# S x ahead of the values, value copies behind the exponentials, and both halves of the second convolution ahead of the first, in a graph convolution and attention kernel

## Chip, cores and metric

One Trainium2 chip, one core. The metric is the device time of one execution in microseconds (us). "Profiled execution" is the one execution of the kernel that the hardware profiler recorded; the rows below come from it.

## What is computed

64 graphs of 128 nodes with 256 features each (`x` 64x128x256, `adj` 64x128x128). A hypergraph convolution with residual and layer norm is followed by an attention with residual and layer norm:

```python
def hypergraph_conv(x, adj, W, b):
    H = (adj != 0).astype(x.dtype)
    w = adj.reshape(N, -1)[:, :C]                 # first row of adj
    xw = einsum('ncd,hd->nch', x, W)
    Dn = einsum('nce,ne->nc', H, w);  Dn = where(Dn > 0, 1 / Dn, 0)
    Be = H.sum(axis=1);               Be = where(Be > 0, 1 / Be, 0)
    m = Be[:, :, None] * einsum('nce,nch->neh', H, xw)
    return Dn[:, :, None] * einsum('nce,neh->nch', H, m) + b

h = relu(hypergraph_conv(x, adj, W1, b1))         # 256 -> 512
h = layer_norm(h, gamma, beta)
x = _layernorm(x + hypergraph_conv(h, adj, W2, b2) + x)   # 512 -> 256
q, k, v = x @ Wq.T + bq, x @ Wk.T + bk, x @ Wv.T + bv
p = adj * exp(q @ k.T);  p = p / p.sum(axis=2)
x = _layernorm(x + p @ v)
```

## The kernel before

The 64 graphs are worked on as 32 pairs (G = 2, index g). The convolution's two products with H are folded into one 128x128 matrix S per graph (`s_mat`), so that a convolution is a product with S and a product with a weight matrix. All matmuls with weights are made in three passes on halves (hi and lo) of the operands, `three_passes`, lines 300 to 302 for every one of them.

The loop has one iteration (a period) per pair, unrolled over a ring of four slots; five pairs are in flight at different stages. `p.back(n)` is the pair that came n iterations earlier. Each engine has its own `iteration(p)`, a list of steps written out by hand, and works it off strictly in that order; semaphores are the only link between engines. The order within these lists is what the change edits.

**TensorE** (`iteration`, from line 436; line of its matmuls in brackets): `sh` of pair back(2), g = 1 then 0 (S h, 371); `x1_transposed` of back(3) (390); `attention` of back(4) (433); `out2` of back(2), g = 1; `out1` of back(1), g = 1 then 0; `out2` of back(2), g = 0; `node_matrix` of p (341); `z_transposed` of back(3); `values` of back(3); `sx` of p (S x, 350); `scores` of back(3) (423). out1 is the first convolution's product with W1, out2 the second's with W2; z is x1 times the folded query and key weights. Each half of out2 has a PSUM bank of its own; out1's two banks are also those that attention writes.

**ScalarE (ACT)** makes the copies out of PSUM (hi halves, `copy_x1T`, `copy_zT`, `copy_values`), `relu` (526), `normalise_h` (h_norm, 533), `exponential` (581) and `normalise_y` (592). `copy_values` (572) writes `val`, of which column D holds the score bias, and stands last in the list; `normalise_h` of the next iteration comes right behind it.

**VectorE (DVE)** makes the lo halves, the two convolutions' ends (`first_conv` 757, `second_conv` 780), the statistics of three layer norms (`statistics` 724, one per half; `moments` 739 with eps added at 742), `shift_h` (765), `score_bias` (805), `normalise_x1` (789) and attention's end (816). Layer norm 1 (ln1) is that of h, ln2 that of x1, ln3 that of y.

**GpSimd (POOL)** raises variance plus eps to the power -1/2 (`rsqrt`, 925), for ln1, ln2 and ln3 in this order, and makes the edge weights, the residual, `pT` (adj times the exponentials, 987) and smaller terms. **SyncE** issues all loads and stores of the loop; its list is not touched.

The chain of layer norm 1 runs through four engines: `first_conv` (needs out1) - `relu` - `statistics`, `moments` - `rsqrt` - `shift_h` - `normalise_h` - `sh` of the next iteration.

Of the kernel before, what the change touches and what calls it, by code (L numbers as in the profile page):

```python
# [28 lines left out]
ALU = mybir.AluOpType  # L29
# [5 lines left out]
G = 2  # L35
# [35 lines left out]
def build(nc, x, adj, w1, b1, gamma, beta, w2, b2, wq_w, wq_b, wk_w, wk_b, wv_w, wv_b, out):  # L71
# [27 lines left out]
    with ExitStack() as ctx:  # L99
# [33 lines left out]
        zero_row = sb("zero_row", [P, G])  # L133

# [163 lines left out]
        def _(pe):  # L298
# [137 lines left out]
            def iteration(p):  # L436
                sh(p.back(2), 1)
                sh(p.back(2), 0)
                x1_transposed(p.back(3))
                attention(p.back(4))  # L440
                out2(p.back(2), 1)
                out1(p.back(1), 1)
                out1(p.back(1), 0)
                out2(p.back(2), 0)
                node_matrix(p)
                z_transposed(p.back(3))
                values(p.back(3))
# [6 lines left out]
            pe.wait_ge(consts_set, 4)  # L454
# [20 lines left out]
        def _(act):  # L475
# [91 lines left out]
            def copy_values(p):  # L567
                if p.exists():
                    wait(act, att_done, p.back(1).number + 1)
                    wait(act, val_done, p.number + 1)  # L570
                    for g in range(G):
                        last = act.activation(val[:, g, 0:D + 1], b_val[g][:, 0:D + 1], ACT.Copy)  # L572
                    last.then_inc(val_copied, 1)
# [22 lines left out]
            def iteration(p):  # L596
                normalise_h(p.back(2), 1)
                normalise_h(p.back(2), 0)
                exponential(p.back(4))
                split_sx(p.back(1))  # L600
                split_sh(p.back(2), 1)
                normalise_y(p.back(5))
                split_sh(p.back(2), 0)
                split_x1T(p.back(3))
                relu(p.back(1), 1)
                copy_x1T(p.back(3))
                relu(p.back(1), 0)
                copy_s(p)
                copy_zT(p.back(3))
                copy_values(p.back(3))  # L610
# [26 lines left out]
            copy_values(pair(PAIRS - 1))  # L637
# [4 lines left out]
        def _(dve):  # L642
# [33 lines left out]
            def split_wvT():  # L676
                dve.wait_ge(wvT_hi_ready, 1)
                dve.tensor_tensor(wvT_lo[:, :, 0:D], wvT[:, :, :],
                                  wvT_hi[:, :, 0:D].bitcast(F32), ALU.subtract).then_inc(wvT_lo_ready, 1)
                dve.wait_ge(wvT_hi_ready, 2)  # L680
                dve.tensor_tensor(wvT_lo[:, :, D:D + 1], wkb.unsqueeze(2), wvT_hi[:, :, D:D + 1].bitcast(F32),
                                  ALU.subtract).then_inc(wvT_lo_ready, 1)
                dve.wait_ge(consts_set, 4)
                for t in (wvT_hi, wvT_lo):
                    dve.tensor_copy(t[:, :, D + 1:D + 2], zero_row[:, :].unsqueeze(2)).then_inc(wvT_lo_ready, 1)
# [30 lines left out]
            ln1 = (h_relu, relu_done, ln1_stats, stats1, ln1_mv, mv1, ln1_ve, ve1, EPS, rstd1)  # L716
            ln2 = (u, u_ready, ln2_stats, stats2, ln2_mv, mv2, ln2_ve, ve2, EPS / 4, rstd2)
            ln3 = (y_pre, y_pre_ready, ln3_stats, stats3, ln3_mv, mv3, ln3_ve, ve3, EPS, shift3)
# [7 lines left out]
            def moments_can_start(p, ln):  # L726

                stats_done, taken = ln[3], ln[9]
                if p.exists():
                    wait(dve, taken, p.number)  # L730
                    for g in range(G):
                        wait(dve, stats_done[g], p.number + 1)

            def moments(p, ln):

                stats, mv, mv_done, ve, ve_done, eps = ln[2], ln[4], ln[5], ln[6], ln[7], ln[8]
# [134 lines left out]
            split_wvT()  # L871
            first_conv(pair(1), 1)
            second_conv(pair(0), 1)
# [3 lines left out]
            second_conv(pair(PAIRS - 1), 0)  # L877
# [16 lines left out]
        def _(pool):  # L894
# [6 lines left out]
            pool.memset(val[:, :, D + 1:D + 2], 1.0).then_inc(consts_set, 1)  # L901
# [20 lines left out]
            def rsqrt(p, ve, ve_done, rstd, rstd_done):  # L922

                wait(pool, ve_done, p.number + 1)
# [29 lines left out]
            def rstd_of_h(p):  # L954
                if p.exists():
                    for g in range(G):
                        wait(pool, h_ready[g], p.back(1).number + 1)
                    rsqrt(p, ln1_ve, ve1, ln1_rstd, rstd1)

            def rstd_of_x1(p):  # L960
                if p.exists():
                    wait(pool, x1_ready, p.back(1).number + 1)
                    rsqrt(p, ln2_ve, ve2, ln2_rstd, rstd2)

            def rstd_of_y(p):
                if p.exists():
                    wait(pool, y_ready, p.back(1).number + 1)
                    rsqrt(p, ln3_ve, ve3, ln3_rstd, rstd3)
# [33 lines left out]
            pool.wait_ge(consts_set, 4)  # L1002
# [51 lines left out]
```

## Time and profile before

| what | value |
|---|---|
| median of 3 runs | 494.2 us (494.12 to 494.89) |
| profiled execution: time, span from first to last instruction | 494.53 us, 492.7 us |
| mean granted TensorE clock, share of full | 0.983 |
| TensorE matmuls busy | 464.0 us, 94% of the span, 3364 instructions |
| VectorE busy | 382.4 us, 78% |
| GpSimd busy | 287.7 us, 58% |
| ScalarE busy | 277.9 us, 56% |
| DMA | 27.90 MB, mean 57 GB/s |
| share of TensorE in the chain that ended last | 86% |

The time has 1.8 us outside the span. Busy shares are means over the whole span: the loop, the start-up before it (until about 54 us, when five pairs are in flight) and the drain (from about 461 us) have different limits, so the profile is read by stage, by the timeline of one period, and by the waits. A row of a timeline gives the start, the duration, the engine, the line and what it writes from what; in square brackets stands how long the engine was idle just before, and which instruction ended that. Matmuls are pipelined, so a matmul's duration is longer than its share of TensorE's time; the distance from one product's first matmul to the next one's is the better measure. DVE and ACT rows overlap a little for the same reason.

### The profile page before, as it was taken

What the parts mean: (1) busy time and instruction counts of PE and PEld (TensorE: products, weight loads), DVE (VectorE), ACT (ScalarE), POOL (GpSimd) and SP (SyncE); (2) the same over time, 40 slices, a digit from 0 to 9 for tenths busy, and PEclk for the clock granted to TensorE, in tenths of its full rate; (3) what the DMA queues carried; (4) which work ended last, traced back from release to release, by engine and by line L of the source; (5) the groups of instructions that cost most, each with busy time, mean ns of one, the idle gap of its engine ahead of it and who ended that gap; (6) DMA issues with size and microseconds to landing.
All of it is one profiled execution on the core that took longest, in us unless ns stands there. A gap on an engine that the chain in (4) does not pass through costs nothing.

```text
span 492.7 us, 11659 instructions
## 1 busy us (share of the span) xinstructions
PE 464.0 (94%) x3364; PEld 431.9 (88%) x3364; DVE 382.4 (78%) x1294; ACT 277.9 (56%) x584; POOL 287.7 (58%) x428
## 2 busy tenths in 40 slices
PE   3787999999999999999999999999999999999981
PEld 2687999999999999999999999999999999999870
DVE  2667788888888788887888888888888888887742
ACT  2334466555565665556656655566566555665642
POOL 2235556656675566566765666667566556676532
PEclk9988999999999999999999999999999999999995
DMA  8211010112212102111211021212111111110001
GB/s 260 102 45 43 3 50 23 59 65 65 67 65 65 32 34 64 64 64 64 64 64 34 31 64 64 64 64 64 59 33 36 64 65 54 55 35 33 21 23 43
DMA packets 19966, 27.90 MB, mean 57 GB/s; under 512 B 2528, under 2 KB 10976, under 8 KB 19936
## 3 DMA queue, kind: packets, MB, share of 16 engines
q1 hardware_dynamic: 19296, 26.75, 16.7%
q10 hardware_dynamic: 576, 0.79, 0.5%
q8 instruction: 14, 0.23, 0.2%
q14 instruction: 16, 0.13, 0.1%
q0 software_dynamic: 64, 0.00, 0.0%
HBM read 19.14 MB, written 8.39 MB: 56 GB/s over the span
## 4 chain that ended last, share of the span: by engine, by line
PE 86%; DVE 2%; issue 2%; ACT 1%; POOL 0%; ACTq 0%; DVEq 0%; POOLq 0%
PE bank L300 19%; PE bank L301 18%; PE bank L302 18%; PE bank L371 11%; PE bank L433 6%; PE bank L423 5%; PE bank L350 5%; PE bank L390 3%; PE bank L341 3%; DVE x L789 0%; POOL ln_rstd L925 0%; DVE y_pre L816 0%; DVE sh_lo L772 0%; ACT h_norm L533 0%; ACT val L572 0%
## 5 line engine op out<-in xcount | busy, mean ns | idle before, releaser
L925 POOL TENSOR_TENSOR ln_rstd<-ln_ve,neg_half 128x2 f32<-128x2 f32 x96 | 69.8, 727 | 132.1 <-DVE ln_ve L742 132.1
L526 ACT ACTIVATE h_relu<-h_pre 128x512 f32<-128x512 f32 x64 | 40.4, 632 | 115.5 <-DVE h_pre L757 115.1
L300 PE MATMUL bank<-w2g_hi,sh_hi 128*128 128x256 f32 x256 | 74.6, 291 | 1.1 <-DVE sh_lo L772 1.1
L302 PE MATMUL bank<-w2g_hi,sh_lo 128*128 128x256 f32 x256 | 72.1, 282 | 0.0
L301 PE MATMUL bank<-w2g_lo,sh_hi 128*128 128x256 f32 x256 | 72.1, 282 | 0.0
L371 PE MATMUL bank<-s_mat,h_norm 128*128 128x128 f32 x512 | 66.1, 284 | 5.1 <-ACT h_norm L533 5.1
L371 PEld LDWEIGHTS bank<-s_mat,h_norm 128*128 128x128 f32 x512 | 62.6, 200 | 6.2 <-issue 5.0
L300 PEld LDWEIGHTS bank<-w2g_hi,sh_hi 128*128 128x128 f32 x256 | 48.1, 188 | 9.5 <-issue 7.8
L757 DVE SCALAR_TENSOR_TENSOR h_pre<-bank,dn,b_rows 128x512 f32<-128x512 f32 x64 | 47.7, 747 | 6.8 <-PE bank L302 4.1
L300 PE MATMUL bank<-w1T_hi,sx_hi 128*128 128x512 f32 x128 | 52.1, 407 | 0.2 <-DVE y_pre L816 0.2
L302 PE MATMUL bank<-w1T_hi,sx_lo 128*128 128x512 f32 x128 | 50.4, 394 | 0.0
L301 PE MATMUL bank<-w1T_lo,sx_hi 128*128 128x512 f32 x128 | 50.2, 392 | 0.0
L533 ACT ACTIVATE h_norm<-h_relu,ln_shift,ln_rstd 128x512 f32<-128x512 f32 x64 | 48.5, 809 | 3.0 <-DVE ln_shift L765 2.9
L301 PEld LDWEIGHTS bank<-w2g_lo,sh_hi 128*128 128x128 f32 x256 | 48.2, 188 | 1.5
L302 PEld LDWEIGHTS bank<-w2g_hi,sh_lo 128*128 128x128 f32 x256 | 48.2, 188 | 0.0
L563 ACT ACTIVATE zT<-bank,small 128x256 f32<-128x256 f32 x64 | 26.8, 470 | 35.2 <-PE bank L302 35.2
L772 DVE TENSOR_TENSOR sh_lo<-bank,sh_hi 128x512 fp32r<-128x512 f32 x64 | 43.8, 684 | 2.6 <-ACT sh_hi L540 2.6
L952 POOL TENSOR_TENSOR resid<-x_in,beta_term 128x512 f32<-128x512 f32 x32 | 41.2, 1289 | 5.3 <-POOL beta_term L943 4.7
L724 DVE BATCH_NORM_STATS2 ln_stats<-h_relu 128x6 f32<-128x512 f32 x64 | 43.7, 683 | 0.5 <-ACT h_relu L526 0.5
L979 POOL TENSOR_TENSOR x_bv<-x,bv_rows 128x512 f32<-128x512 f32 x32 | 41.4, 1295 | 3.1 <-DVE y_pre L816 3.1
L540 ACT ACTIVATE sh_hi<-bank 128x512 fp32r<-128x512 f32 x64 | 39.1, 611 | 4.1 <-PE bank L371 3.9
L919 POOL TENSOR_TENSOR hb<-hT,be 128x256 f32<-128x256 f32 x32 | 19.6, 614 | 36.8 <-DVE be L700 36.8
(97 smaller groups left out, 1277.3 us busy)
## 6 DMA issues: line engine op xcount, KB each, us to landing
x_in<-in_x_dram SPq DMA_DIRECT2D x32, 256.0 KB, 2.7
out_dram<-y SPq DMA_DIRECT2D x32, 256.0 KB, 2.1
adj_in<-in_adj_dram SPq DMA_DIRECT2D x32, 128.0 KB, 2.7
adjT<-in_adj_dram SPq DMA_DIRECT2D x32, 128.0 KB, 2.5
w1T<-in_L_gnn_W_dram SPq DMA_DIRECT2D x1, 512.0 KB, 5.6
w2T<-in_L_gnn_W_dram ACTq DMA_DIRECT2D x1, 512.0 KB, 6.0
wvT<-in_L_gnn_Wv_w_dram ACTq DMA_DIRECT2D x1, 256.0 KB, 6.7
wq_nat<-in_L_gnn_Wq_w_dram SPq DMA_DIRECT2D x1, 256.0 KB, 6.6
```

The source lines that it names most:

```text
L300: pe.matmul(psum, hi, r_hi, start=start, stop=False)
L301: pe.matmul(psum, hi, r_lo, start=False, stop=False)
L302: return pe.matmul(psum, lo, r_hi, start=False, stop=stop)
L371: last = pe.matmul(b_conv2[g][:, hc * C:(hc + 1) * C], h_norm[:, g, hc * P:(hc + 1) * P], s_mat[:, p.slot, g, 0:C], start=True, stop=True)
L526: act.activation(h_relu[:, g, :], h_pre[:, g, :], ACT.Relu).then_inc(relu_done[g], 1)
L533: act.activation(h_norm[:, g, :], h_relu[:, g, :], ACT.Identity, scale=ln1_rstd[:, g:g + 1], bias=ln1_shift[:, g:g + 1]).then_inc(h_ready[ ...
L724: dve.bn_stats(stats[:, g, :], src[:, g, :]).then_inc(stats_done[g], 1)
L757: dve.scalar_tensor_tensor(h_pre[:, g, :], b_out1[g][:, :], dn[:, p.slot, g:g + 1], b1_rows[:, :], ALU.mult, ALU.add).then_inc(pre1_done[g ...
L772: dve.tensor_tensor(sh_lo[:, g], b_conv2[g][:, :].rearrange("p (c n) -> p c n", c=HC), sh_hi[:, g].bitcast(F32), ALU.subtract).then_inc(sh ...
L925: pool.tensor_tensor(rstd[:, :], ve[:, :], neg_half[:, :], ALU.pow).then_inc(rstd_done, 1)
L952: pool.tensor_tensor(resid[:, p.slot], x_in[:, p.slot], beta_term[:, :, :], ALU.add).then_inc(resid_ready, 1)
L979: pool.tensor_tensor(x1_bv[:, :, :], x1[:, :, :], bv_rows[:, :].unsqueeze(1).to_broadcast([P, G, D]), ALU.add).then_inc(x1_bv_ready, 1)
```

## The change

- TensorE: `out2` of both halves stands ahead of both of `out1`; `sx` stands ahead of `values`.
- ACT: `copy_values` moves from the end of the list to behind `exponential`, for the pair one iteration older, and copies D columns, without the bias. It waits for `r_ready`. `split_sx` moves to the end of the list, for the iteration's own pair. `split_sh` of both halves stands ahead of `normalise_y`.
- DVE: `second_conv` of both halves stands ahead of `first_conv`. The next iteration begins with the statistics and moments of ln2, then those of ln1 and ln3. eps is no longer added here. `split_sx` comes earlier, ahead of `shift_h`; `split_sh` of both halves ahead of `attention`. `score_bias` reads the bias out of PSUM, in two instructions, instead of `val`.
- POOL: `rsqrt` adds eps first (one more instruction of 128x2 for each of the three layer norms, with a wait for its own end); ln2 comes ahead of ln1. Two rows of constants are set at the start.

```diff
@@ TensorE, iteration
                 attention(p.back(4))
                 out2(p.back(2), 1)
+                out2(p.back(2), 0)
                 out1(p.back(1), 1)
                 out1(p.back(1), 0)
-                out2(p.back(2), 0)
                 node_matrix(p)
                 z_transposed(p.back(3))
-                values(p.back(3))
                 sx(p, 0)
                 sx(p, 1)
+                values(p.back(3))
                 scores(p.back(3))
@@ ACT, copy_values and iteration
                     wait(act, att_done, p.back(1).number + 1)
+                    wait(act, r_ready, p.number + 1)
                     wait(act, val_done, p.number + 1)
                     for g in range(G):
-                        last = act.activation(val[:, g, 0:D + 1], b_val[g][:, 0:D + 1], ACT.Copy)
+                        last = act.activation(val[:, g, 0:D], b_val[g][:, 0:D], ACT.Copy)
...
                 exponential(p.back(4))
-                split_sx(p.back(1))
+                copy_values(p.back(4))
                 split_sh(p.back(2), 1)
+                split_sh(p.back(2), 0)
                 normalise_y(p.back(5))
-                split_sh(p.back(2), 0)
                 split_x1T(p.back(3))
                 relu(p.back(1), 1)
                 copy_x1T(p.back(3))
                 relu(p.back(1), 0)
                 copy_s(p)
                 copy_zT(p.back(3))
-                copy_values(p.back(3))
+                split_sx(p)
@@ DVE, moments, score_bias and iteration
                     last.then_inc(mv_done, 1)
-                    wait(dve, mv_done, p.number + 1)
-                    dve.tensor_scalar(ve[:, :], mv[:, :, 1], eps, None, ALU.add).then_inc(ve_done, 1)
...
-                    wait(dve, val_copied, p.number + 1)
-                    dve.tensor_scalar(r_bias[:, :], val[:, :, D], bqbk, None, ALU.add).then_inc(r_ready, 1)
+                    wait(dve, val_done, p.number + 1)
+                    for g in range(G):
+                        last = dve.tensor_scalar(r_bias[:, g:g + 1], b_val[g][:, D:D + 1], bqbk, None, ALU.add)
+                    last.then_inc(r_ready, 1)
...
+                statistics(p.back(3), ln2, 1)
+                statistics(p.back(3), ln2, 0)
+                moments_can_start(p.back(3), ln2)
                 statistics(p.back(2), ln1, 1)
-                second_conv(p.back(3), 0)
+                moments(p.back(3), ln2)
                 statistics(p.back(2), ln1, 0)
                 moments_can_start(p.back(2), ln1)
-                statistics(p.back(3), ln2, 1)
+                statistics(p.back(5), ln3, 0)
                 moments(p.back(2), ln1)
-                statistics(p.back(3), ln2, 0)
-                statistics(p.back(5), ln3, 0)
                 statistics(p.back(5), ln3, 1)
-                moments_can_start(p.back(3), ln2)
+                moments_can_start(p.back(5), ln3)
+                split_sx(p.back(1))
+                moments(p.back(5), ln3)
                 shift_h(p.back(2))
-                moments(p.back(3), ln2)
-                moments_can_start(p.back(5), ln3)
                 score_bias(p.back(4))
-                moments(p.back(5), ln3)
                 node_weights(p.back(1))
                 normalise_x1(p.back(3))
-                split_sx(p.back(1))
                 split_sh(p.back(2), 1)
+                split_sh(p.back(2), 0)
                 attention(p.back(4))
                 incidence(p)
-                split_sh(p.back(2), 0)
                 split_x1T(p.back(3))
+                second_conv(p.back(2), 1)
+                second_conv(p.back(2), 0)
                 first_conv(p.back(1), 1)
-                second_conv(p.back(2), 1)
                 first_conv(p.back(1), 0)
@@ POOL, rsqrt and iteration
-            def rsqrt(p, ve, ve_done, rstd, rstd_done):
+            def rsqrt(p, mv, mv_done, eps, ve, ve_done, rstd, rstd_done):
+                wait(pool, mv_done, p.number + 1)
+                pool.tensor_tensor(ve[:, :], mv[:, :, 1], eps, ALU.add).then_inc(ve_done, 1)
                 wait(pool, ve_done, p.number + 1)
                 pool.tensor_tensor(rstd[:, :], ve[:, :], neg_half[:, :], ALU.pow).then_inc(rstd_done, 1)
...
+                rstd_of_x1(p.back(3))
                 rstd_of_h(p.back(2))
-                rstd_of_x1(p.back(3))
                 rstd_of_y(p.back(5))
```

## Rows read from the trace of the kernel before

**Rows 1.** Busy time by stretch: us, busy (x count) of each engine, PEclk, DMA share, GB/s.

```profile
54.19:448.22 394.03, 393.60 (x2914) 368.76 (x2913) 326.52 (x1118) 236.66 (x503) 248.49 (x362) 1.00 0.16 53
461.65:480.40 18.75, 15.89 (x120) 14.67 (x120) 9.99 (x31) 10.10 (x23) 9.41 (x14) 1.00 0.08 29
480.40:492.70 12.30, 2.12 (x5) 1.17 (x4) 2.73 (x13) 2.81 (x6) 2.77 (x7) 0.58 0.11 43
```

**Rows 2.** TensorE timeline: starts of S h. Columns: start us, us, engine, line, tiles, count.

```profile
39.15 3.44 PE L371 MATMUL bank<-s_mat,h_norm 128*128 128x128 f32 x16 [2.33 <-ACT h_norm L533]
...
293.86 1.95 PE L371 MATMUL bank<-s_mat,h_norm 128*128 128x128 f32 x16
...
307.83 1.95 PE L371 MATMUL bank<-s_mat,h_norm 128*128 128x128 f32 x16
...
461.65 2.05 PE L371 MATMUL bank<-s_mat,h_norm 128*128 128x128 f32 x16 [0.62 <-ACT h_norm L533]
```

**Rows 3.** Timeline of ScalarE (ACT), 293.5 to 310 us.

```profile
301.72 0.58 ACT L555 ACTIVATE x1T<-bank 128x512 f32<-128x512 f32 x1
302.47 0.63 ACT L526 ACTIVATE h_relu<-h_pre 128x512 f32<-128x512 f32 x1 [0.17 <-DVE h_pre L757]
...
306.30 0.66 ACT L572 ACTIVATE val<-bank 128x257 f32<-128x257 f32 x2 [0.60 <-PE bank L302]
306.85 1.51 ACT L533 ACTIVATE h_norm<-h_relu,ln_shift,ln_rstd 128x512 f32<-128x512 f32 x2
```

**Rows 4.** Timeline of TensorE, 293.5 to 310 us: first matmul of each product.

```profile
298.57 0.39 PE L300 MATMUL bank<-w1T_hi,sx_hi 128*128 128x512 f32 x1
...
301.32 0.28 PE L300 MATMUL bank<-w2g_hi,sh_hi 128*128 128x256 f32 x1
...
302.74 0.61 PE L341 MATMUL bank<-hb,hT 128*128 128x130 f32 x4
303.10 0.36 PE L300 MATMUL bank<-x1T_hi,mT_hi 128*128 128x256 f32 x1
...
304.60 0.28 PE L300 MATMUL bank<-wvT_hi,x1T_hi 128*128 128x258 f32 x1
...
306.04 1.05 PE L350 MATMUL bank<-s_mat,x_in 128*128 128x128 f32 x8
```

**Rows 5.** Timeline of VectorE (DVE), 293.5 to 310 us.

```profile
301.62 0.75 DVE L757 SCALAR_TENSOR_TENSOR h_pre<-bank,dn,b_rows 128x512 f32<-128x512 f32 x1
...
303.04 0.48 DVE L780 SCALAR_TENSOR_TENSOR u<-bank,dn,resid 128x256 f32<-128x256 f32 x1
303.44 0.68 DVE L724 BATCH_NORM_STATS2 ln_stats<-h_relu 128x6 f32<-128x512 f32 x1
304.21 0.43 DVE L724 BATCH_NORM_STATS2 ln_stats<-u 128x6 f32<-128x256 f32 x1
304.56 0.23 DVE L739 BATCH_NORM_AGGREGATE ln_mv<-ln_stats 128x2 f32<-128x6 f32 x2
304.82 0.17 DVE L742 TENSOR_SCALAR ln_ve<-ln_mv 128x2 f32<-128x2 f32 x1
...
306.00 0.16 DVE L765 SCALAR_TENSOR_TENSOR ln_shift<-ln_mv,ln_rstd 128x2 f32<-128x2 f32 x1
```

**Rows 6.** Timeline of GpSimd (POOL), 293.5 to 310 us.

```profile
305.16 0.70 POOL L925 TENSOR_TENSOR ln_rstd<-ln_ve,neg_half 128x2 f32<-128x2 f32 x1 [2.53 <-DVE ln_ve L742]
...
308.47 0.19 POOL L969 TENSOR_TENSOR ln_neg<-zero_row,ln_mv 128x2 f32<-128x2 f32 x1
308.81 0.19 POOL L972 TENSOR_TENSOR ln_shift<-ln_neg,ln_rstd 128x2 f32<-128x2 f32 x1
```

**Rows 7.** Timeline of all engines, 466 to 483.5 us.

```profile
466.97 0.36 PE L300 MATMUL bank<-w2g_hi,sh_hi 128*128 128x256 f32 x1 [0.54 <-DVE sh_lo L772]
...
480.77 0.62 ACT L581 ACTIVATE e_mat<-bank,r_bias 128x128 f32<-128x128 f32 x2 [0.45 <-DVE r_bias L805]
...
482.34 0.73 POOL L987 TENSOR_TENSOR pT<-adjT,e_mat 128x256 f32<-128x256 f32 x1
```

More of the change, by code:

```diff
@@ L133, in build @@
         zero_row = sb("zero_row", [P, G])
+        eps_row = sb("eps_row", [P, G])
+        eps_quarter = sb("eps_quarter", [P, G])
         x_in = sb("x_in", [P, RING, G, D])
@@ L441, in iteration @@
                 out2(p.back(2), 1)
+                out2(p.back(2), 0)
                 out1(p.back(1), 1)
                 out1(p.back(1), 0)
-                out2(p.back(2), 0)
                 node_matrix(p)
                 z_transposed(p.back(3))
-                values(p.back(3))
                 sx(p, 0)
                 sx(p, 1)
+                values(p.back(3))
                 scores(p.back(3))
             beta_w2()
-            pe.wait_ge(consts_set, 4)
+            pe.wait_ge(consts_set, 6)
             node_matrix(pair(0))
@@ L629, in _ @@
             copy_s(pair(2))
+            split_sx(pair(2))
             over_pairs(act, iteration, start=3, end=PAIRS + 2)
             exponential(pair(PAIRS - 2))
+            copy_values(pair(PAIRS - 2))
             split_x1T(pair(PAIRS - 1))
@@ L636, in _ @@
             copy_zT(pair(PAIRS - 1))
-            copy_values(pair(PAIRS - 1))
             iteration(pair(PAIRS + 3))
@@ L682, in split_wvT @@
                                   ALU.subtract).then_inc(wvT_lo_ready, 1)
-                dve.wait_ge(consts_set, 4)
+                dve.wait_ge(consts_set, 6)
                 for t in (wvT_hi, wvT_lo):
@@ L713, in node_weights @@
                                              ALU.mult).then_inc(dn_ready, 1)
-            ln1 = (h_relu, relu_done, ln1_stats, stats1, ln1_mv, mv1, ln1_ve, ve1, EPS, rstd1)
-            ln2 = (u, u_ready, ln2_stats, stats2, ln2_mv, mv2, ln2_ve, ve2, EPS / 4, rstd2)
-            ln3 = (y_pre, y_pre_ready, ln3_stats, stats3, ln3_mv, mv3, ln3_ve, ve3, EPS, shift3)
+            ln1 = (h_relu, relu_done, ln1_stats, stats1, ln1_mv, mv1, rstd1)
+            ln2 = (u, u_ready, ln2_stats, stats2, ln2_mv, mv2, rstd2)
+            ln3 = (y_pre, y_pre_ready, ln3_stats, stats3, ln3_mv, mv3, shift3)
             def statistics(p, ln, g):
@@ L726, in moments_can_start @@
             def moments_can_start(p, ln):
-                stats_done, taken = ln[3], ln[9]
+                stats_done, taken = ln[3], ln[6]
                 if p.exists():
@@ L734, in moments @@
             def moments(p, ln):
-                stats, mv, mv_done, ve, ve_done, eps = ln[2], ln[4], ln[5], ln[6], ln[7], ln[8]
+                stats, mv, mv_done = ln[2], ln[4], ln[5]
                 if p.exists():
@@ L871, in _ @@
             split_wvT()
+            second_conv(pair(0), 1)
+            second_conv(pair(0), 0)
             first_conv(pair(1), 1)
-            second_conv(pair(0), 1)
             first_conv(pair(1), 0)
             over_pairs(dve, iteration, start=3, end=PAIRS + 2)
-            second_conv(pair(PAIRS - 1), 0)
             statistics(pair(PAIRS - 1), ln2, 1)
@@ L900, in _ @@
             pool.memset(zero_row[:, :], 0.0).then_inc(consts_set, 1)
-            pool.memset(val[:, :, D + 1:D + 2], 1.0).then_inc(consts_set, 1)
+            pool.memset(eps_row[:, :], EPS).then_inc(consts_set, 1)
+            pool.memset(eps_quarter[:, :], EPS / 4).then_inc(consts_set, 1)
+            pool.memset(val[:, :, D:D + 2], 1.0).then_inc(consts_set, 1)
             pool.memset(hb[:, :, C + 1:C + 2], 1.0).then_inc(consts_set, 1)
@@ L957, in rstd_of_h @@
                         wait(pool, h_ready[g], p.back(1).number + 1)
-                    rsqrt(p, ln1_ve, ve1, ln1_rstd, rstd1)
+                    rsqrt(p, ln1_mv, mv1, eps_row[:, :], ln1_ve, ve1, ln1_rstd, rstd1)
             def rstd_of_x1(p):
@@ L962, in rstd_of_x1 @@
                     wait(pool, x1_ready, p.back(1).number + 1)
-                    rsqrt(p, ln2_ve, ve2, ln2_rstd, rstd2)
+                    rsqrt(p, ln2_mv, mv2, eps_quarter[:, :], ln2_ve, ve2, ln2_rstd, rstd2)
             def rstd_of_y(p):
@@ L967, in rstd_of_y @@
                     wait(pool, y_ready, p.back(1).number + 1)
-                    rsqrt(p, ln3_ve, ve3, ln3_rstd, rstd3)
+                    rsqrt(p, ln3_mv, mv3, eps_row[:, :], ln3_ve, ve3, ln3_rstd, rstd3)
                     pool.tensor_tensor(ln3_neg[:, :], zero_row[:, :], ln3_mv[:, :, 0], ALU.subtract).then_inc(neg3, 1)
@@ L1000, in iteration @@
                 degree_term(p.back(1))
-            pool.wait_ge(consts_set, 4)
+            pool.wait_ge(consts_set, 6)
             iteration(pair(0))
```

## Prediction

> **What bounds the kernel now.** I read the busy times by stage first. Over 28 periods of the loop (394.03 us) TensorE is busy for 393.60 us at granted clock 1.00, the 2.4 GHz level [rows 1]: it waits for practically nothing, and no reordering can make a period shorter than its matmuls. Next I took the starts of one group of matmuls, S h (`sh`, L371), from the TensorE timeline: they stand 13.97 us apart in a plain period [rows 2], and 394.03 / 28 = 14.07 us on the mean of the stretch [rows 1]. At best some 28 x 0.10 = 2.8 us can be gained there. So the question is what else is nearly as long as a period. The waits say where to look: the ACT copy of the values waits for PE and stands right ahead of h_norm, which TensorE needs next [rows 3].
>
> I use two marks. **S** is the start of a pair's S h. **T0** is the moment at which TensorE has issued all of out1 of the next pair (its second half, g = 0, is last) and goes on: 301.32 in the period that begins at S = 293.86 [rows 2, 4]. From T0 a chain runs that no engine can skip: first_conv(0) on DVE, relu on ACT, bn_stats and bn_aggr on DVE, the power on POOL, the shift on DVE, h_norm on ACT, then S h. The period is (S to T0) + (T0 to the next S). Now it is 7.46 + 6.51 = 13.97. In the 6.51 TensorE does out2(0) 1.42 (301.32 to 302.74), node_matrix 0.36, z 1.50, values 1.44, S x and scores together 1.79 [rows 2, 4]. That is the cover under which the chain hides, and it hides with little to spare: the h_norm half with which S h starts (g = 1) begins at 306.85 and takes some 0.8 of the 1.51 for both, so it ends near 307.66, against 307.83 [rows 2, 3].
>
> **The change, part by part.** (a) out2(0) goes ahead of out1. TensorE's work is the same, but 1.42 us of it leaves the cover behind T0 and lies between S and T0: S to T0 becomes 7.46 + 1.42 = 8.88, and the cover becomes 6.51 - 1.42 = 5.09 us. This is the edit that counts.
>
> (b) The chain behind T0, step by step in the new order, all in us after T0. first_conv(0) starts at 0.30 (301.62) and ends at 1.05 [rows 5]. The next DVE instruction can issue about 0.08 before the end of the one ahead (u ends at 303.52, the next starts at 303.44) [rows 5], so at 0.97. There the new order has the two statistics of ln2, which the old order had behind those of ln1: one every 0.35 (304.21 to 304.56), each 0.43 long; then a wait for their end costs 0.09 (303.44 + 0.68 = 304.12, next at 304.21) [rows 5]. So statistics(ln1, 1) starts at 0.97 + 0.35 + 0.43 + 0.09 = 1.84, and 0.60 later, at 2.44, come the two bn_aggr of ln2 (0.16 until the next can issue), and statistics(ln1, 0) starts at 2.60. Its source is there: relu(0) follows first_conv(0) by 0.10 (302.37 to 302.47) and takes 0.63 [rows 3, 5], so it ends at 1.78. The old order started it at 303.44, at 2.12: the removed second_conv(0) gives back 0.24, and the ln2 work put ahead costs more. Then 0.68, the wait 0.09 and one ln3 statistic 0.35: bn_aggr of ln1 at 3.72, ended at 3.95.
>
> (c) eps is added on POOL instead of DVE. Now bn_aggr ends at 304.79, the DVE add at 304.99, and the power starts at 305.16 [rows 5, 6]: 0.37 between. No row shows the new POOL add. Its nearest row is POOL's subtraction of the same 128x2 moments, 0.19 long, whose reader on POOL starts 0.15 after its end (308.81 behind 308.47 + 0.19) [rows 6]; with the 0.17 from DVE to POOL the new step is 0.17 + 0.2 + 0.15 = 0.52. From below it could cost 0.37, as now; from above 1.1, if the add took as long as the power (0.70) [rows 6]. I take 0.52, the row of its own shape. Power from 4.47 to 5.17 us; the shift 0.14 later (305.86 to 306.00), 0.16 long [rows 5, 6], ends at 5.47; split_sx and the ln3 moments stand ahead of it on DVE and fit in before (sx_hi is written near 4.2 by the sum in (d)).
>
> (d) ACT loses the value copy ahead of h_norm. Now that copy (306.30, 0.66) ends at 306.96, and h_norm is issued behind it at 306.85, that is at 5.53, although the shift was there at 306.16, at 4.84 [rows 3, 5]. This 0.6 to 0.7 is what the move removes, and steps (b) and (c) give it back: h_norm can then start 0.10 after 5.47 (as relu follows first_conv), at 5.57. Its first half ends near 6.38, and S h follows within 0.17 (307.66 to 307.83), near T0 + 6.45, against 6.51 before. In the same place ACT now has split_sx; it needs S x, which ends near 3.4, so it is done near 4.2 and ACT is free.
>
> (e) TensorE meets a smaller wait on the way, because its order now asks sooner for a copy that ACT makes behind a relu. z needs copy_x1T, which stands behind relu(1) on ACT. Half of out1 is (301.32 - 298.57) / 2 = 1.38 [rows 4], so relu(1) ends near T0 + 0.4 and the copy (0.58 [rows 3]) near 0.9; z starts at about 1.0 where TensorE arrives at 0.36. That is 0.6 us of idle, and the arrival at S h moves from 5.09 to 5.7. It costs nothing as long as h_norm comes at 6.4; with a faster chain it would be the bound. S x ahead of the values needs s_copied near 2.1 and is asked for at 2.5: hidden.
>
> (f) The rest is off the path, and its cover is the time between S and T0. On ACT the two h_norm halves, exponential and copy_values follow each other to 5.57 + 1.4 + 0.5 + 0.66 = 8.1, S + 1.7 [rows 3, 7]; attention asks for val and pT behind S h (1.95 long) and the transposes, at some S + 2.2. split_sh and sh_lo(1) end near S + 3.0, and out2(1) comes 1.42 ahead of 298.57, at S + 3.3 [rows 2, 4]; sh_lo(0) and y_pre are due 1.4 and 2.8 us later. Without that cover each would add its lateness to every period. No DMA is moved: SP's queue is the same, and POOL's two moved steps are the rsqrt pairs alone. The score bias, now two instructions on PSUM, is done before exp. The smallest margin is 0.2 us, so up to 0.3 per period may be added here; below, nothing can be gained.
>
> **The sum.** A period becomes 8.88 + 6.45 = 15.33 us. The mean now is 0.10 above the plain period (14.07 against 13.97) through small delays that a chain outlasts only in part; I add 0.02 and take 15.35. Then 28 x (15.35 - 14.07) = +35.8 us. The last period, without node_matrix and S x, runs from 448.22 to 461.65 now, 13.43 us, and already waits 0.62 for h_norm [rows 1, 2]; the chain is the same, so 15.3, +1.9. The two start-up periods (pairs 0 to 2) take the same loss of cover; 1.4 to 2.5 each, I take 2.0, so +4.0. The drain gains: exp at 480.77 waited 0.45 for the score bias; pT began at 482.34, 0.95 after exp's end at 481.39, because POOL first served an ln3 chain that stood behind that bias on DVE; out2(0) waited 0.54 for sh_lo [rows 7]. Together -1.9, and +0.1 for the POOL add: -1.8 (between 0 and -3). Sum: 35.8 + 1.9 + 4.0 - 1.8 = +39.9. The profiled execution took 494.53 us (span 492.7), 0.3 above the median of 494.2, so about 534 us.
>
> Bounds: the chain 0.35 shorter (no waits for statistics, the add at 0.37) or 0.35 longer (a margin of (f) missed, or the add nearer 1.1) times 28 is 10 us each way: 524 to 545 for this case.
>
> **Rivals.** *TensorE's own order sets the period.* If h_norm came before TensorE arrives, the wait in (e) would rule: 8.88 + 5.7 = 14.6, 28 x 0.5 + 7.7 less the drain, about 514 us. For it: the value copy is out of h_norm's way. Against: it asks for a chain 0.75 shorter than the sum of rows. Chance 0.08.
>
> *Not slower.* The chain hides under the 5.09 us left, z finds its copy, every wait is gone and the drain gains: 494.5 - 2.8 - 1.8 = 490 us. It decides at one place: h_norm's first half must end by T0 + 5.0. With nothing queued ahead of any step on any engine the same rows add up to about 5.4 (first_conv 1.05, relu 0.73, statistics 0.78, bn_aggr 0.32, add 0.52, power 0.70, shift 0.30, h_norm 0.91, S h 0.07, each with its wait); only waits shorter than any shown would do. Also here: that the first statistics of ln1 and the ln2 work move into idle DVE time, which the written order does not let them. Chance 0.07 (faster 0.05, the same 0.02).
>
> *The clock falls in each period.* TensorE would idle 1.3 us of 15.3. If that brought the 1.2 GHz level to S h once per period, S h would take 3.44 as at 39.15 instead of 1.95 [rows 2], 28 x 1.5 = 42 us more, about 576. Against it: from 461.65 to 480.40 TensorE was busy for 15.89 of 18.75 us, less than the 91% forecast here, at clock 1.00; the fall came in the stretch with 2.12 of 12.30 [rows 1]. Chance 0.05. The Trainium skill ("TensorE: Matmul & The Clock Gate", section "A second HAM failure mode: psum-queue depth-cycling") says that short idle spells between groups of matmuls, repeated in every iteration, can make the clock swing between its two levels; by that rule the 576 would be the forecast, and the trace does not bear it out at the idle share named here.
>
> **How the numbers follow.** The forecast has 0.80, at 534 us. Its own range is 524 to 545; the range of 8 in 10 reaches down to TensorE's own order, 513, and up to 545. Below that lie the 7 in 100 of the second rival, above the clock. Faster or slower by over 0.2% is what a measurement can tell: 0.05 faster, 0.02 within, 0.93 slower.
>
> **What would show it.** In the changed profile S h starts about 15.3 us apart; TensorE idles before L371 with h_norm as releaser (some 0.7 each, near 20 us in all) and before z with x1T as releaser (0.6 each); h_norm starts about 5.5 us after T0 behind the shift, not behind val; the power starts near T0 + 4.5. Idle before z alone would be the first rival; starts 13.97 apart the second; a granted clock below 0.9 in the loop the third. The forecast is wrong if DVE starts statistics(ln1, 0) well before T0 + 2.5.

## The result and the profile after

The changed kernel takes 527.74 us (median of 4 runs, 527.26 to 528.72); the kernel before, run beside it, 494.54 us. The ratio is 1.067, 95% interval 1.0645 to 1.0695. The profiled execution took 528.05 us with a span of 526.2, against 494.53 and 492.7: the span is 33.5 us longer.

TensorE issues the same 3364 matmuls and is busy for 90% of the longer span, where it was busy for 94%. The busy times by stretch say where the 33.5 us lie (columns as in [rows 1]). The first row is the loop, from S h of pair 2 to S h of pair 30, 28 periods; then the two parts of one period, S to T0 and T0 to the next S; then the last period and the drain.

```profile
58.21:482.71 424.50, 399.90 (x2913) 370.21 (x2913) 314.18 (x1065) 238.34 (x503) 267.25 (x447) 1.00 0.15 49
301.17:309.93 8.76, 8.76 (x61) 8.14 (x62) 5.68 (x18) 4.47 (x11) 6.73 (x11) 1.00 0.29 90
309.93:316.23 6.30, 5.50 (x45) 5.14 (x43) 5.50 (x21) 4.04 (x9) 2.78 (x8) 1.00 0.00 0
482.71:497.81 15.10, 12.94 (x92) 11.71 (x92) 10.12 (x30) 7.66 (x17) 9.01 (x17) 1.00 0.09 27
497.81:526.20 28.39, 16.95 (x124) 15.23 (x124) 11.45 (x40) 13.08 (x31) 12.01 (x22) 0.91 0.10 38
```

Against [rows 1, 2]: S h of pair 2 comes at 58.21 instead of 54.19, +4.02; the 28 periods take 424.50 instead of 394.03, +30.47, at the same granted clock 1.00; the last period 15.10 instead of 13.43, +1.67; the drain 28.39 instead of 31.05 (461.65 to 492.70), -2.66. The sum is +33.5. TensorE had 0.43 us of idle in the loop before; now it has 424.50 - 399.90 = 24.6, in the second part of the period (6.30 - 5.50 = 0.80; in S to T0 it has none). The waits name the owners (engine, line, releaser: us in total, times, longest).

```profile
ACT h_norm L535 <- DVE ln_shift L767: 38.8, 31, 2.2
PE bank L373 <- ACT h_norm L535: 20.4, 32, 3.9
PE bank L302 <- ACT x1T L557: 13.7, 31, 1.1
DVE ln_shift L767 <- POOL ln_rstd L933: 2.7, 2, 2.2
```

The TensorE timeline of one period shows both waits in place. L373 is S h (371 before), L343 node_matrix, where T0 is read, and L302 with x1T the start of z.

```profile
301.17 2.05 PE L373 MATMUL bank<-s_mat,h_norm 128*128 128x128 f32 x16 [0.69 <-ACT h_norm L535]
303.06 0.60 PE L392 MATMUL bank<-ident,x 128*128 128x128 f32 x4
303.49 1.04 PE L435 MATMUL bank<-val,pT 128*128 128x258 f32 x4
304.23 0.41 PE L302 MATMUL bank<-w2g_hi,sh_hi 128*128 128x256 f32 x1
...
309.93 0.61 PE L343 MATMUL bank<-hb,hT 128*128 128x130 f32 x4
310.91 0.36 PE L302 MATMUL bank<-x1T_hi,mT_hi 128*128 128x256 f32 x1 [0.37 <-ACT x1T L557]
...
316.23 1.94 PE L373 MATMUL bank<-s_mat,h_norm 128*128 128x128 f32 x15 [0.43 <-ACT h_norm L535]
```

This period is 316.23 - 301.17 = 15.06 us long, 8.76 + 6.30, where before had 7.46 + 6.51. The chain behind T0 = 309.93 answers to [rows 3, 5, 6]. First the DVE timeline; its first two rows are from the end of the period before, for the "issue" waits that stand there once in four periods.

```profile
298.08 0.43 DVE L728 BATCH_NORM_STATS2 ln_stats<-y_pre 128x6 f32<-128x256 f32 x1 [0.20 <-issue]
299.24 0.69 DVE L751 TENSOR_TENSOR sx_lo<-bank,sx_hi 128x512 fp32r<-128x512 f32 x1 [0.27 <-issue]
...
310.89 0.75 DVE L728 BATCH_NORM_STATS2 ln_stats<-u 128x6 f32<-128x256 f32 x2
...
312.49 0.66 DVE L728 BATCH_NORM_STATS2 ln_stats<-h_relu 128x6 f32<-128x512 f32 x1
...
313.58 0.23 DVE L743 BATCH_NORM_AGGREGATE ln_mv<-ln_stats 128x2 f32<-128x6 f32 x2
...
314.31 0.69 DVE L751 TENSOR_TENSOR sx_lo<-bank,sx_hi 128x512 fp32r<-128x512 f32 x1 [0.19 <-ACT sx_hi L521]
314.92 0.24 DVE L743 BATCH_NORM_AGGREGATE ln_mv<-ln_stats 128x2 f32<-128x6 f32 x2
315.09 0.16 DVE L767 SCALAR_TENSOR_TENSOR ln_shift<-ln_mv,ln_rstd 128x2 f32<-128x2 f32 x1
```

POOL's timeline, ln1's add and power:

```profile
313.98 0.20 POOL L931 TENSOR_TENSOR ln_ve<-ln_mv,eps_row 128x2 f32<-128x2 f32 x1 [0.20 <-DVE ln_mv L743]
314.26 0.69 POOL L933 TENSOR_TENSOR ln_rstd<-ln_ve,neg_half 128x2 f32<-128x2 f32 x1
```

ACT's, the end of its list and h_norm:

```profile
313.58 0.60 ACT L521 ACTIVATE sx_hi<-bank 128x512 fp32r<-128x512 f32 x1
315.37 1.52 ACT L535 ACTIVATE h_norm<-h_relu,ln_shift,ln_rstd 128x512 f32<-128x512 f32 x2 [1.19 <-DVE ln_shift L767]
```

After T0: the two statistics of ln2 (310.89) stand ahead, statistics(ln1, 0) starts at T0 + 2.56, bn_aggr of ln1 ends at 313.81 = T0 + 3.88, the power starts at T0 + 4.33, the shift at T0 + 5.16, h_norm at T0 + 5.44 and S h at T0 + 6.30. h_norm now waits 1.19 us for the shift, where [rows 3] had it behind the value copy without a gap. TensorE follows h_norm. The shift itself has two paths that end together: the power, which ends 0.14 ahead of it, and DVE's own queue, in which sx_lo (314.31, after a wait for ACT's sx_hi) and the bn_aggr of ln3 (314.92) stand ahead of it. In the loop DVE is never idle just before the shift; its two waits for the power lie outside the loop. The "issue" waits (298.08, 299.24) make the period of that place, 285.74 to 301.17, 15.43 us long; they account for most of the 0.10 by which the mean, 424.50 / 28 = 15.16, is above the plain 15.06.

### The profile page after: what moved, and what is told of

It is laid out like the page before. It is cut to its first block and busy times, and to the rows that moved or that the text cites. A ratio compares the mean times of both kernels' runs of the same rounds, so it can differ in the third digit from the quotient of the medians.

```text
span 526.2 us, 11699 instructions
## 1 busy us (share of the span) xinstructions
PE 471.3 (90%) x3364; PEld 434.4 (83%) x3364; DVE 368.1 (70%) x1230; ACT 279.2 (53%) x584; POOL 308.3 (59%) x526
## 5 line engine op out<-in xcount | busy, mean ns | idle before, releaser
L373 PE MATMUL bank<-s_mat,h_norm 128*128 128x128 f32 x512 | 69.0, 291 | 20.4 <-ACT h_norm L535 20.4
L373 PEld LDWEIGHTS bank<-s_mat,h_norm 128*128 128x128 f32 x512 | 62.8, 200 | 26.3 <-ACT h_norm L535 16.1
L774 DVE TENSOR_TENSOR sh_lo<-bank,sh_hi 128x512 fp32r<-128x512 f32 x64 | 41.5, 687 | 58.6 <-ACT sh_hi L542 58.6
L302 PE MATMUL bank<-w2g_hi,sh_hi 128*128 128x256 f32 x256 | 74.4, 291 | 0.0
L933 POOL TENSOR_TENSOR ln_rstd<-ln_ve,neg_half 128x2 f32<-128x2 f32 x96 | 67.4, 702 | 7.5
L931 POOL TENSOR_TENSOR ln_ve<-ln_mv,eps_quarter 128x2 f32<-128x2 f32 x32 | 6.3, 196 | 89.4 <-DVE ln_mv L743 89.4
L302 PEld LDWEIGHTS bank<-w2g_hi,sh_hi 128*128 128x128 f32 x256 | 48.1, 188 | 4.2 <-issue 0.3
L302 PE MATMUL bank<-x1T_hi,mT_hi 128*128 128x256 f32 x128 | 38.4, 300 | 13.7 <-ACT x1T L557 13.7
L302 PE MATMUL bank<-w1T_hi,sx_hi 128*128 128x512 f32 x128 | 50.5, 395 | 0.0
```

Source lines behind the costliest of these rows:

```text
L302: pe.matmul(psum, hi, r_hi, start=start, stop=False)
L373: last = pe.matmul(b_conv2[g][:, hc * C:(hc + 1) * C], h_norm[:, g, hc * P:(hc + 1) * P], s_mat[:, p.slot, g, 0:C], start=True, stop=True)
L774: dve.tensor_tensor(sh_lo[:, g], b_conv2[g][:, :].rearrange("p (c n) -> p c n", c=HC), sh_hi[:, g].bitcast(F32), ALU.subtract).then_inc(sh ...
L933: pool.tensor_tensor(rstd[:, :], ve[:, :], neg_half[:, :], ALU.pow).then_inc(rstd_done, 1)
```

## Experiments

The theory: a period is (S to T0) + (ln1's chain from T0 to S h); out2(0) ahead of out1 takes 1.42 us of cover from the chain, and ln2 ahead of ln1 on DVE makes the chain longer; the other edits are no part of the loss. Rivals: TensorE's own waits (z for x1T) set the period; the POOL add does; S x ahead or the moved copies do. Ratios are to the kernel before, with 95% intervals.

**out2(0) ahead of out1, alone.** Into the kernel before, with the halves of sh and u that go with it:

```diff
@@ TensorE
                 out2(p.back(2), 1)
+                out2(p.back(2), 0)
                 out1(p.back(1), 1)
                 out1(p.back(1), 0)
-                out2(p.back(2), 0)
@@ ACT: split_sh(0) ahead of normalise_y; DVE: split_sh(0) ahead of attention,
@@ second_conv(1) and (0) ahead of first_conv(1) and (0)
```

> The kernel before with one part of the change: out2(0) ahead of out1 on TensorE, with what it needs (split_sh(0) earlier on ACT and DVE, second_conv(0) ahead of first_conv). Statistics of ln1 stay first, eps stays on DVE, value copies and S x stay where they were. Theory: S to T0 grows by 1.42, and behind T0 the value copy and TensorE's order bring S h to about T0 + 5.7: period 14.5, 508 to 514 us. Rival (this move alone costs nothing, because TensorE does the same work): 493 to 495 us. Rival (it costs its whole 1.42 us per period): 530 to 535 us.

Measured: 513.13 us, 1.0356 (1.0319 to 1.0393). This one edit costs 18.0 us against the kernel before beside it (495.17), more than half of the whole loss. TensorE in one period (L341 is node_matrix, so T0):

```profile
301.96 0.61 PE L341 MATMUL bank<-hb,hT 128*128 128x130 f32 x4
302.99 0.36 PE L300 MATMUL bank<-x1T_hi,mT_hi 128*128 128x256 f32 x1 [0.42 <-ACT x1T L555]
307.72 0.50 PE L371 MATMUL bank<-s_mat,h_norm 128*128 128x128 f32 x3
```

From T0 to S h are 5.76 us, 0.54 less than after; only z's wait is left. The 5.76 is the 5.09 of work plus 0.67 by which z starts late: 302.99 - 301.96 = 1.03, where node_matrix leaves TensorE free at 0.36. So what the lost cover costs when it is alone is z's wait. The chain is close behind: h_norm is issued at 306.74, so its first half (some 0.8) ends within 0.2 us of S h.

**ln1 first on DVE and POOL.** The changed kernel, with ln1's steps ahead of ln2's and split_sx behind the shift:

```diff
@@ DVE
-                statistics(p.back(3), ln2, 1)
-                statistics(p.back(3), ln2, 0)
-                moments_can_start(p.back(3), ln2)
                 statistics(p.back(2), ln1, 1)
-                moments(p.back(3), ln2)
                 statistics(p.back(2), ln1, 0)
                 moments_can_start(p.back(2), ln1)
+                statistics(p.back(3), ln2, 1)
                 moments(p.back(2), ln1)
...
+                shift_h(p.back(2))
+                moments(p.back(3), ln2)
...
                 split_sx(p.back(1))
                 moments(p.back(5), ln3)
-                shift_h(p.back(2))
@@ POOL: rstd_of_h ahead of rstd_of_x1
```

> The changed kernel with the DVE and POOL lists serving ln1 ahead of ln2 again, and split_sx behind shift_h; TensorE's and ACT's lists as changed. Theory: the chain behind T0 loses the ln2 work ahead of it (0.6 to 0.7 us), h_norm's first half ends near T0 + 5.6, and TensorE's own arrival at T0 + 5.7 becomes the bound: period about 14.5, 28 x 0.6 = 17 us less, 509 to 512 us. Rival (TensorE's order alone sets the period, or the 1.42 us is lost whatever the chain does): no change, 526 to 528 us.

Measured: 512.40 us, 1.0347 (1.031 to 1.0384), where after has 1.067: the order on DVE is worth 0.032. The waits of TensorE:

```profile
PE bank L302 <- ACT x1T L557: 13.9, 31, 1.1
PE bank L373 <- ACT h_norm L535: 4.8, 3, 2.5
```

z still waits; S h waits only 3 times, in the start-up and the drain. The cover alone costs 0.036 (the run above), the order on DVE 0.032, together 0.068 against the 0.067 of the change. The two shares start from different kernels, so the sum points to these two as the whole loss but does not prove it; the last pair of runs takes both back at once. The 0.032 is also that of two moves together, ln1 ahead of ln2 and split_sx behind the shift. By the rows of the changed kernel, where DVE's queue with split_sx ends together with the power, an earlier power alone would have gained little; no run separates the two.

**Is it z's wait now?** The kernel just told, with x1T copied ahead of relu(1):

```diff
@@ ACT
-                relu(p.back(1), 1)
                 copy_x1T(p.back(3))
+                relu(p.back(1), 1)
                 relu(p.back(1), 0)
```

> As e2_ln1_first, and copy_x1T ahead of relu(1) on ACT, so that z need not wait. Theory: TensorE arrives 0.6 us earlier, but the chain (S h at about T0 + 5.65) is nearly as long as the arrival it replaces: 1 to 4 us less than e2_ln1_first, 506 to 510 us. Rival (the wait of z costs its full 0.4 to 0.6 us per period): 11 to 17 us less, 494 to 499 us.

Measured: 513.32 us, 1.0359 (1.0322 to 1.0396): no gain, above the range expected. z's wait is gone, and the time with it is not (its waits, then TensorE's timeline):

```profile
PE bank L373 <- ACT h_norm L535: 6.4, 3, 2.5
PE bank L302 <- ACT x1T L557: 1.1, 1, 1.1
```

```profile
301.80 0.61 PE L343 MATMUL bank<-hb,hT 128*128 128x130 f32 x4
303.98 1.15 PE L352 MATMUL bank<-s_mat,x_in 128*128 128x128 f32 x8 [0.17 <-ACT s_mat L513]
307.40 2.05 PE L373 MATMUL bank<-s_mat,h_norm 128*128 128x128 f32 x16
```

S h stands at T0 + 5.60, where the 5.09 us of work and 0.17 of wait would have brought TensorE by T0 + 5.3. h_norm, started at 306.54 with halves of 0.8, sets it. In the kernel with ln1 first, z's wait brings S h to T0 + 5.73; the 0.13 gained here is lost again between S and the next node_matrix, some 9.0 us instead of 8.9. For the changed kernel it follows from the rows, and was not tried there, that z's wait lies inside the wait for h_norm and costs nothing.

**The power of ln1, or of ln3, twice.** The extra result is not used.

```diff
@@ POOL, rsqrt (for ln1 in one kernel, for ln3 in the other)
+                if twice:
+                    pool.tensor_tensor(spare[:, :], ve[:, :], neg_half[:, :], ALU.pow)
                 pool.tensor_tensor(rstd[:, :], ve[:, :], neg_half[:, :], ALU.pow).then_inc(rstd_done, 1)
```

> The changed kernel with the power of ln1 made twice on POOL, the first into a tile that nobody reads. Theory (the chain of ln1 sets the period): 0.65 to 0.70 us more in each of some 30 periods, 547 to 550 us. Rival (TensorE's order sets it): 526 to 530 us.

> The changed kernel with the power of ln3 (not ln1) made twice on POOL, the first into a tile that nobody reads: the same added work as in e8_power_twice_ln1, on a branch that ends at pT, where POOL idles 0.7 us. Theory (the chain of ln1 alone sets the period): 526 to 531 us. Rival (any work added on POOL costs, whatever its branch): 547 to 550 us.

Measured: for ln1 549.11 us, 1.1089 (1.1061 to 1.1117), 0.042 or 20.7 us above after (0.042 x 494.5): 0.63 for each of the 28 periods and some five others, where an extra power takes 0.65 on POOL. For ln3 530.15 us, 1.0697 (1.0671 to 1.0722), which can't be told from after's 1.067 (1.0645 to 1.0695). The same instruction costs nearly its whole length on ln1's chain and nothing that shows beside it. The time follows ln1's chain, not POOL's load. In the ln1 case DVE waits for the power ahead of every shift, where after had two such waits:

```profile
DVE ln_shift L768 <- POOL ln_rstd L936: 20.9, 32, 2.8
```

TensorE waits 42.1 us for h_norm instead of 20.4, and the granted clock of the loop stays at 1.00:

```profile
60.89:455.03 394.14, 355.40 (x2601) 329.68 (x2601) 283.01 (x951) 212.59 (x449) 255.22 (x425) 1.00 0.15 48
```

**eps back on DVE.** The changed kernel, with bn_aggr followed by the add on DVE as before:

```diff
@@ DVE, moments
                     last.then_inc(mv_done, 1)
+                    wait(dve, mv_done, p.number + 1)
+                    dve.tensor_scalar(ve[:, :], mv[:, :, 1], eps, None, ALU.add).then_inc(ve_done, 1)
@@ POOL, rsqrt
-                wait(pool, mv_done, p.number + 1)
-                pool.tensor_tensor(ve[:, :], mv[:, :, 1], eps, ALU.add).then_inc(ve_done, 1)
```

> The changed kernel with eps added on DVE again, as before. Theory: between the end of bn_aggr and the power stand 0.45 us now and 0.37 then, so the chain loses some 0.08 us per period, but the DVE adds queue ahead of other chain steps again (0.1 each): 525 to 528 us, little or nothing. Rival (the POOL add is the main part of the loss): 15 us or more less, at most 513 us.

Measured: 547.16 us, 1.1055 (1.1028 to 1.1083): 0.0385 or 19.0 us slower than after, where a small gain or none was expected: a miss. POOL's power of ln1, and DVE's rows up to the shift, in the period with T0 = 288.81:

```profile
293.30 0.69 POOL L933 TENSOR_TENSOR ln_rstd<-ln_ve,neg_half 128x2 f32<-128x2 f32 x1 [0.79 <-DVE ln_ve L746]
```

```profile
293.64 0.69 DVE L753 TENSOR_TENSOR sx_lo<-bank,sx_hi 128x512 fp32r<-128x512 f32 x1 [0.19 <-DVE ln_stats L728]
294.25 0.24 DVE L743 BATCH_NORM_AGGREGATE ln_mv<-ln_stats 128x2 f32<-128x6 f32 x2
294.52 0.17 DVE L746 TENSOR_SCALAR ln_ve<-ln_mv 128x2 f32<-128x2 f32 x1
294.64 0.16 DVE L769 SCALAR_TENSOR_TENSOR ln_shift<-ln_mv,ln_rstd 128x2 f32<-128x2 f32 x1
```

The power ends at 293.99 = T0 + 5.18, 0.16 later than after, since the add of ln2 with its wait stands ahead of ln1's statistics. But the shift comes 0.65 behind it instead of 0.14: DVE works off split_sx, bn_aggr and the add of ln3 first. Shift and S h come 0.67 later than after (T0 + 5.83 and 6.97); 28 x 0.67 = 18.8 of the 19.0. In the changed kernel the shift stands 0.14 behind the power and 0.17 behind the start of the bn_aggr of ln3 (315.09, 314.92): two chains that end together, and DVE time added ahead of the shift is on the path, as POOL time ahead of the power is.

**S x ahead of the values, alone**, and **the value copies behind the exponentials, alone**, each into the kernel before:

```diff
@@ TensorE (first kernel)
-                values(p.back(3))
                 sx(p, 0)
                 sx(p, 1)
+                values(p.back(3))
@@ ACT (second kernel; score_bias reads PSUM, as in the change)
                 exponential(p.back(4))
+                copy_values(p.back(4))
                 split_sx(p.back(1))
...
-                copy_values(p.back(3))
```

> The kernel before with one part of the change: S x ahead of the values on TensorE, all else as before, so the value copy still stands ahead of h_norm on ACT. Theory: the values end 0.89 us later, the value copy and h_norm behind it too; h_norm's first half ends near T0 + 7.2 and S h starts near T0 + 7.35 against 6.51: 0.8 us per period, 514 to 520 us. Rival (TensorE does the same work, so the order is free): 493 to 496 us.

> The kernel before with one part of the change: the value copies behind the exponentials, and the score bias read out of PSUM; all else as before. Theory: in the loop h_norm comes 0.5 us sooner, but TensorE is the bound, so at most the 0.1 us per period of small waits is gained; in the drain exp no longer waits for the score bias and pT follows sooner, 1.0 to 1.5 us: 491.5 to 493.5 us. Rival (h_norm behind the value copy is the bound of the kernel before): 480 us.

Measured: S x ahead 520.34 us, 1.0516 (1.0489 to 1.0543), just above its range; copies moved 500.14 us, 1.0105 (1.0084 to 1.0125), a miss by 7 us. The first fence is ACT with S x ahead, in the period with node_matrix at 289.30; the second DVE's and the third TensorE's wait with the copies moved.

```profile
293.76 0.66 ACT L572 ACTIVATE val<-bank 128x257 f32<-128x257 f32 x2 [1.50 <-PE bank L302]
294.46 1.52 ACT L533 ACTIVATE h_norm<-h_relu,ln_shift,ln_rstd 128x512 f32<-128x512 f32 x2
```

```profile
313.85 0.69 DVE L750 TENSOR_TENSOR sx_lo<-bank,sx_hi 128x512 fp32r<-128x512 f32 x1 [1.42 <-ACT sx_hi L519]
314.46 0.68 DVE L773 TENSOR_TENSOR sh_lo<-bank,sh_hi 128x512 fp32r<-128x512 f32 x1
```

```profile
PE bank L300 <- DVE sh_lo L773: 7.6, 30, 0.5
```

With S x ahead, the values end later, so their copy starts 4.46 behind node_matrix instead of 3.56 (306.30 - 302.74 [rows 3, 4]), and h_norm queues behind it. S h comes 5.88 behind node_matrix in a plain period instead of 5.09, and S to node_matrix takes some 0.1 more: 0.9 a period, and 28 x 0.9 = 25.2 against the 24.9 measured (520.34 - 495.42). With the copies moved, h_norm is free, but copy_values now stands beside split_sx between exp and sh_hi on ACT, and DVE's sh_lo waits behind split_sx; out2(1) then waits 0.25 each period for sh_lo. In the change split_sx has left that place, so this wait is not there.

**All but the cover and ln2 first.** The changed kernel with out2(0) back behind out1, second_conv(0) back in the next iteration, and ln1 first as above:

```diff
@@ TensorE
                 out2(p.back(2), 1)
-                out2(p.back(2), 0)
                 out1(p.back(1), 1)
                 out1(p.back(1), 0)
+                out2(p.back(2), 0)
@@ DVE: second_conv(0) behind statistics(ln1, 1) of the next iteration; ln1's steps first
```

> The changed kernel with out2(0) put back behind out1 on TensorE, second_conv(0) put back into the next iteration, and ln1 ahead of ln2 on DVE and POOL; S x ahead of the values, the value copies behind the exponentials and eps on POOL stay. Theory (the cover behind T0 sets the period): the 1.42 us of out2(0) cover the chain again, h_norm's first half ends near T0 + 5.8, TensorE arrives at T0 + 6.51, so the period is TensorE's own, 13.97 to 14.05 us, and the drain keeps its gain of 2.7 us: 490 to 492 us. Rival (the loss comes from the POOL add, the S x order or the moved copies): these are all still there, so 515 to 528 us.

and the same with the values ahead of S x again:

```diff
@@ TensorE
                 z_transposed(p.back(3))
+                values(p.back(3))
                 sx(p, 0)
                 sx(p, 1)
-                values(p.back(3))
```

> e1_out2_behind with the values ahead of S x on TensorE again. Theory (the three remaining edits need each other): split_sx stands ahead of h_norm on ACT and now waits for S x, which ends 1.44 us later, near T0 + 5.6; h_norm's first half then ends near T0 + 7.2 and S h starts near T0 + 7.3: 0.8 us per period more than e1_out2_behind, 512 to 519 us. Rival (the order of S x and the values is free in this kernel): 490 to 493 us.

Measured: 491.44 us, 0.9924 (0.9897 to 0.9951), 0.8% below the kernel before: with the cover back and ln1 first the loss is gone, though S x ahead, the moved copies and eps on POOL are all still there. No run takes back the cover alone, so what ln2 first costs under the full cover is not known. With the values ahead again 523.94 us, 1.0565 (1.0541 to 1.0588), in the direction expected but above the range. The loop and the drain of the first, then ACT of the second, with node_matrix at 306.84:

```profile
53.51:446.45 392.94, 391.02 (x2914) 369.35 (x2913) 318.51 (x1064) 245.55 (x503) 263.95 (x446) 1.00 0.17 53
...
459.88:488.40 28.52, 17.04 (x124) 15.29 (x124) 12.29 (x42) 13.05 (x31) 13.25 (x26) 0.89 0.10 38
```

```profile
311.29 0.60 ACT L521 ACTIVATE sx_hi<-bank 128x512 fp32r<-128x512 f32 x1 [1.51 <-PE bank L352]
311.79 1.51 ACT L535 ACTIVATE h_norm<-h_relu,ln_shift,ln_rstd 128x512 f32<-128x512 f32 x2
```

A period is 392.94 / 28 = 14.03 against 14.07, and the drain 28.52 against 31.05: 2.5 of the 4.3 us that its span lost lie there. The second kernel shows what the two copies are about. One of values and S x is TensorE's last product but one; its copy must not stand ahead of h_norm on ACT. Here split_sx does, waits 1.51 us for S x and holds h_norm (S h 5.80 behind node_matrix instead of 5.07), as the value copy did with S x ahead. That is the 0.7 to 0.8 expected; S to node_matrix also grew, from 8.96 to some 9.35, which was not expected and whose cause stays open. The first two parts of the title bring no loss together, with the rest of this kernel, and a loss each when alone in the kernel before.

## Why the prediction was right, and where it missed

The forecast was 534, 6.3 us high. The sign, the place and the chain behind T0 are as forecast; a second path that ends together with that chain was taken to be slack. By its own steps:

- **(a) The cover.** S to T0 was to be 8.88 and is 8.76 in the period shown, up to 8.83 in others. The 7.46 from before held 1.00 us between the starts of attention (L433) and out2(1) for four matmuls that take 0.74 after (303.49 to 304.23); S h takes 0.11 more (1.89 to the transposes, before 1.78). The rows of before:

```profile
293.86 1.95 PE L371 MATMUL bank<-s_mat,h_norm 128*128 128x128 f32 x16
295.64 0.60 PE L390 MATMUL bank<-ident,x 128*128 128x128 f32 x4
296.08 1.04 PE L433 MATMUL bank<-val,pT 128*128 128x258 f32 x4
297.08 0.36 PE L300 MATMUL bank<-w2g_hi,sh_hi 128*128 128x256 f32 x1
```

- **(b) DVE's order.** Statistics(ln1, 0) at T0 + 2.60, measured 2.56; bn_aggr ended at 3.95, measured 3.88.
- **(c) The POOL add, and what stands ahead of the shift.** The step from bn_aggr to the power was put at 0.52 and measured 0.45: the power starts 0.08 behind the add, not 0.15 as in the row it was taken from. That is 0.07 of size. The step that missed is the one behind it: split_sx and the ln3 moments "fit in before" the shift with nothing to spare, and this margin had no number. From the forecast 4.2 for sx_hi, with sx_lo (0.69) and the two bn_aggr behind it, DVE's queue would come to the shift some 0.2 us ahead of the 5.31 forecast for it; the trace shows no such margin. That DVE's queue came no later than the power is luck. For the same reason the add on DVE, 0.15 cheaper by the 0.37 from before, is not cheaper in this order: it is 0.67 a period dearer (the run with eps on DVE), because the adds hold DVE ahead of the shift. The upper bound 1.1 is 1.02 by its own terms (0.17 + 0.70 + 0.15).
- **(d) h_norm** at T0 + 5.57, measured 5.44; S h at 6.45, measured 6.30. ACT was free by T0 + 4.25, as said.
- **(e) z's wait** came as forecast: z starts at T0 + 0.98 (about 1.0 forecast), 0.62 behind the 0.36 at which TensorE could begin. The profile shows 0.37 to 0.43 of idle, since it counts from the modelled end of node_matrix. That it is hidden here is read from the rows. The idle ahead of S h, "some 0.7 each, near 20 us in all", is 0.43 in a plain period (0.58 counted from where TensorE could begin); the total of 20.4 is luck, since 3.94 of it stands before one S h of the start-up, and the loop has 13.5 in 29 waits.
- **(f)** No margin behind S was missed: S to T0 has no idle.
- **The sum.** A period is 15.16 on the mean, not 15.35: the chain -0.15, S to T0 -0.12, and +0.08 for the periods longer than the plain one, mostly by the "issue" waits, which a chain on the path does not absorb (0.02 allowed, 0.10 measured). 28 x 0.19 = 5.3 of the excess, and the drain 0.9 (-2.66, not -1.8). Start-up (+4.0) and last period (+1.9, measured 1.7) held.

Of the rivals, TensorE's own order is what remains when ln1 is put first: 512.40, priced at 514, and there the chain ends 0.13 us ahead of it. The 7.7 in that price has no source; the prediction's own +4.0 and +1.9 make 5.9, and the price 512. Not slower asked for h_norm's first half by T0 + 5.0; even with ln1 first S h comes at T0 + 5.60 or later. The clock did not fall in the loop, although TensorE idles twice in every period, 24.6 of 424.50 us, and in the run with ln1's power twice 38.7 of 394.14. The Trainium skill ("TensorE: Matmul & The Clock Gate", section "A second HAM failure mode: psum-queue depth-cycling") tells of a kernel whose short idle spells between groups made the clock swing; here the granted clock is 1.00 in both stretches.

## What to carry to other kernels

When engines work off written lists, give each stage's end to a chain and count the work behind which the chain hides; moving work of the engine that waits for it from behind the chain's start to ahead of it costs the chain's excess in full, though no engine does more. Count as well what stands in the queue ahead of every step of the chain, on each engine: two queues can end together, and then a step that looks cheaper on one of them can cost more in all. A copy that waits for the last product but one must not stand ahead of the copy that the next product needs.

## What the runs showed of the hardware

- A POOL add of 128x2 takes 0.20 us and its reader on POOL starts 0.08 after it; the power takes 0.69 to 0.70 in most rows and, issued twice in a row, 0.65 from start to start. I had 0.15 for the handover, from a reader that waits for two semaphores; whether that is the reason was not tried.
- Once in four periods, as many as the body of the unrolled loop holds, DVE has two waits for "issue" of 0.20 and 0.27 us. DVE's rows of before show no such wait between 237 and 312 us. With DVE on the path the period there is 15.43 instead of 15.06 to 15.13. What fills them was not tried.
- In the start-up TensorE waited 3.94 us for h_norm before S h of pair 1, and S h then took 3.75 us instead of 2.05, at a granted clock of 0.62 over the stretch; TensorE's timeline:

```profile
42.11 3.75 PE L373 MATMUL bank<-s_mat,h_norm 128*128 128x128 f32 x16 [3.94 <-ACT h_norm L535]
```

The busy times of that stretch, with the granted clock behind those of the engines:

```profile
38.00:47.00 9.00, 5.06 (x27) 4.92 (x26) 5.26 (x12) 3.67 (x6) 4.08 (x6) 0.62 0.15 44
```
